# A two-layer graph network on one core: every block as pairs of 128x64 tiles, a ring of 17, and another order in rows 4 to 2

## The edit

Two-product blocks are issued as two pairs of 64-wide tiles per tile of `adj`, in place of two 128-wide ones, and so are the node products, the first self product and the counts. `cat` keeps two parts in place of three, and the ring has 17 slots. In the steps of rows 4 to 2 of the second sweep the two kinds of block alternate one by one. In the second normalisation the product takes the rectified, centred values, and the factor `rstd` is multiplied in afterwards by VectorE (`scale_tiles`), which replaces two copies on ScalarE. Some small steps are placed elsewhere.

```diff
-RING = 15
+RING = 17
-W3 = 3 * F
+TILES = (0, F)
...
     while single or double:
-        blocks += single[:2] + double[:2]
-        single, double = single[2:], double[2:]
+        blocks += single[:1] + double[:1]
+        single, double = single[1:], double[1:]
     return blocks + [(r - 1, r)]
...
-        cat = sb("cat", [P, NB * KT, W3])
+        cat = sb("cat", [P, NB * KT, 2 * F])
...
-            def apart(pair, fresh):
-                one, two = first(pair), second(pair, fresh)
+            def both(pair, fresh=False, one_fresh=None):
+
+                one = first(pair, fresh if one_fresh is None else one_fresh)
+                two = second(pair, fresh)
 
                 def emit(col, n, s, k):
                     one(col, n, s, k)
                     return two(col, n, s, k)
-                return emit
-
-            def both(pair, fresh=False):
-                def emit(col, n, s, k):
-                    tile_mm(pair[0][:, :], weights_of(col, k, 0, 2 * F), n, s, 0, fresh and k == 0)
-                    return tile_mm(pair[1][:, :], weights_of(col, k, F, 3 * F), n, s, 1, fresh and k == 0)
                 return emit
...
             def to_nodes(src, weights):
                 for m in range(QT):
-                    mm = nc.tensor.matmul(prod[:, m * P:(m + 1) * P], src[:, m * P:(m + 1) * P], weights,
-                                          start=True, stop=True, skip_group_check=True)
+                    for t in TILES:
+                        mm = nc.tensor.matmul(prod[t:t + F, m * P:(m + 1) * P], src[:, m * P + t:m * P + t + F], weights,
+                                              start=True, stop=True, skip_group_check=True)
                 mm.then_inc(prod_done, 1)
...
                 for k in range(KT):
-                    mm = nc.tensor.matmul(prod[:, place(k):place(k) + 1], tally_bf[:, k * P:(k + 1) * P], ones[:, :],
-                                          start=True, stop=True, skip_group_check=True)
+                    for t in TILES:
+                        mm = nc.tensor.matmul(prod[t:t + F, place(k):place(k) + 1],
+                                              tally_bf[:, k * P + t:k * P + t + F], ones[:, :],
+                                              start=True, stop=True, skip_group_check=True)
                 mm.then_inc(counts_done, 1)
...
+                nc.vector.tensor_scalar(node[:, :], centred[:, :], 0.0, None, ALU.max).then_inc(h_ready, 1)
...
+            def scale_tiles(r):
+
+                q = LAST - r
+                dve.wait_ge(rstd_ready, NB + q + 1)
+                dve.wait_ge(prod_done, 2 * NB + q + 1)
+                nc.vector.tensor_tensor(cat_part(r, 0), by_tile(prod), spread(rstd[:, :]), ALU.mult).then_inc(scaled, 1)
...
-                act.wait_ge(prod_done, 2 * NB + q + 1)
-                keep_cat(r, 0)
-                keep_cat(r, 2 * F)
```

More of the change, by code:

```diff
@@ L183, in gnn_program @@
         y_ready = sem("y_ready")
+        scaled = sem("scaled")
         counted = sem("counted")
@@ L304, in prepare_products @@
                     pe.wait_ge(self_kept, i)
-                    pe.wait_ge(cat_kept, 2 * i)
-                nc.tensor.matmul(side[0][:, :], w0x, feat_t[:, :], start=True, stop=True, skip_group_check=True)
+                    pe.wait_ge(cat_kept, i)
+                for t in TILES:
+                    nc.tensor.matmul(side[0][t:t + F, :], w0x[:, t:t + F], feat_t[:, :], start=True, stop=True,
+                                     skip_group_check=True)
                 to_nodes(feat_t, w0a)
@@ L313, in x1_products @@
                 pe.wait_ge(act_ready, row + 1)
-                pe.wait_ge(cat_kept, 2 * NB + row)
+                pe.wait_ge(cat_kept, NB + row)
                 pe.wait_ge(self_kept, NB + 2 * row)
@@ L325, in own_part @@
             def own_part(row):
-                pe.wait_ge(cat_kept, 2 * NB + row + 1)
+                pe.wait_ge(cat_kept, NB + row + 1)
                 stream((0, row, row), second(banks[row % 3], row == 0))
@@ L332, in x2_turn @@
                 if r == LAST:
-                    pe.wait_ge(cat_kept, 3 * NB)
+                    pe.wait_ge(cat_kept, 2 * NB)
                 turn(act_t)
@@ L345, in g2_product @@
                     pe.wait_ge(count_read, NB - r)
-                pe.wait_ge(cat_kept, 3 * NB + 2 * (LAST - r))
+                pe.wait_ge(scaled, LAST - r)
                 to_nodes(feat_t, w3[:, :])
             def g2_kept(r):
-                pe.wait_ge(cat_kept, 3 * NB + 2 * (NB - r))
+                pe.wait_ge(scaled, NB - r)
             def down_column(down, col, between={}):
@@ L410, in _ @@
                     ahead = {1: lambda: prepare_turn(i + 2), 3: lambda: prepare_products(i + 2)}
-                pe.wait_ge(cat_kept, 2 * i + 1 if i < 2 else 2 * (i + 1))
+                pe.wait_ge(cat_kept, i + 1)
                 stream((0, 0, col), first(acc[0], i == 0), ahead)
@@ L425, in _ @@
                     elif (r, col) == (1, 0):
-                        emit = apart(pair, True)
+                        emit = both(pair, True, one_fresh=False)
                     else:
@@ L448, in _ @@
             pe.wait_ge(agg2_kept, 2 * LAST)
-            stream((1, LAST - 1, LAST), second(one, True), {1: lambda: x2_turn(LAST)})
+            stream((1, LAST - 1, LAST), second(one, True), {2: lambda: x2_turn(LAST)})
             stream((1, LAST - 2, LAST), second(two, True),
-                   {2: lambda: h2_turn(LAST), 3: lambda: g2_product(LAST)})
+                   {1: lambda: h2_turn(LAST), 2: lambda: g2_product(LAST)})
             g2_kept(LAST)
@@ L493, in _ @@
                         if (row, col) == (6, 1):
-                            between = {3: lambda: h2_turn(0)}
-                        if (row, col) == (7, 1):
-                            between = {1: lambda: g2_product(0)}
+                            between = {1: lambda: h2_turn(0), 3: lambda: g2_product(0)}
                         down_column(row, col, between)
@@ L583, in y_and_norm @@
                 dve.wait_ge(y_ready, 2 * q + 2)
-                norm_first(NB + q, nodes_of(r))
+                i, src = NB + q, nodes_of(r)
+                nc.vector.tensor_reduce(total[:, :], src, AX.X, ALU.add).then_inc(norm_step, 1)
+                dve.wait_ge(norm_step, 6 * i + 1)
+                nc.vector.tensor_scalar(negmean[:, :], total[:, :], -1.0 / F, None, ALU.mult).then_inc(norm_step, 1)
+                dve.wait_ge(norm_step, 6 * i + 2)
+                nc.vector.tensor_tensor(by_tile(centred), src, spread(negmean[:, :]), ALU.add).then_inc(norm_step, 1)
+                dve.wait_ge(norm_step, 6 * i + 3)
+                nc.vector.tensor_scalar(node[:, :], centred[:, :], 0.0, None, ALU.max).then_inc(h_ready, 1)
+                nc.vector.tensor_tensor(by_tile(square), by_tile(centred), by_tile(centred), ALU.mult).then_inc(norm_step, 1)
+                dve.wait_ge(norm_step, 6 * i + 4)
+                nc.vector.tensor_reduce(sqsum[:, :], by_tile(square), AX.X, ALU.add).then_inc(norm_step, 1)
+                dve.wait_ge(norm_step, 6 * i + 5)
+                nc.vector.tensor_scalar(var[:, :], sqsum[:, :], 1.0 / F, EPS, ALU.mult, ALU.add).then_inc(norm_step, 1)
+            def scale_tiles(r):
[3 more added lines that the diff above has]
+                nc.vector.tensor_tensor(cat_part(r, 0), by_tile(prod), spread(rstd[:, :]), ALU.mult).then_inc(scaled, 1)
             def take_column(down, col):
@@ L597, in add_bias @@
             def add_bias(r):
-                dve.wait_ge(cat_kept, 3 * NB + 2 * (NB - r))
+                dve.wait_ge(scaled, NB - r)
                 nc.vector.tensor_tensor(by_tile(biased[r % 2]), cat_part(r, 0),
@@ L653, in _ @@
             y_and_norm(LAST)
-            norm_last(NB)
-            count((1, LAST - 1, LAST))
+            count((1, LAST - 1, LAST), (0,))
+            scale_tiles(LAST)
+            count((1, LAST - 1, LAST), (1, 2, 3))
             take_counts(LAST)
@@ L658, in _ @@
             y_and_norm(LAST - 1)
-            norm_last(NB + 1)
             take_counts(LAST - 1)
+            scale_tiles(LAST - 1)
             count((1, LAST - 2, LAST))
@@ L667, in _ @@
             take_column(LAST - 1, LAST - 1)
-            norm_last(NB + 2)
             take_counts(LAST - 2)
             take_column(LAST, LAST - 1)
-            count((1, LAST - 3, LAST - 1))
+            count((1, LAST - 3, LAST - 1), (0, 1))
+            scale_tiles(LAST - 2)
+            count((1, LAST - 3, LAST - 1), (2, 3))
             count((1, LAST - 3, LAST - 2))
@@ L679, in _ @@
                         take_column(2, 2)
-                        norm_last(NB + LAST - 1)
                         take_counts(1)
@@ L683, in _ @@
                         take_column(row, col)
+                        if i == 2:
+                            scale_tiles(1)
                     elif i == 0:
@@ L686, in _ @@
                         y_and_norm(r)
-                        count((1, row, col), (1,))
```

(20 more changed lines are left out.)

## What the kernel has to compute

```python
deg = max((adj != 0).sum(-1), 1) ** -0.5
h = relu(layernorm(x))
for k in range(2):                                   # products 1 and 2
    h = tanh(concat([adj @ h, h], 1) @ W0[k])
x = x + h
h = relu(layernorm(x))
x = x + relu((h - deg[:, None] * (adj @ h)) @ W1 + b)    # product 3
```

## The kernel as it stood

| | |
|---|---|
| median of 3 runs | 1419.84 us (1418.87 to 1419.99) |
| the profiled execution's own time | 1418.87 us |
| its span in the trace | 1417.0 us |
| TensorE busy | 1399.0 us (99%) |
| VectorE busy | 765.7 us (54%) |
| ScalarE busy | 79.9 us (6%) |
| TensorE's granted clock, of full speed | 1.00 |
| moved by DMA | 542.07 MB, mean 383 GB/s |
| DMA from 40 to 320 us / 600 to 780 us / 1200 to 1290 us | 417 / 299 / 421 GB/s |
| chain that ended last | PE 95%, DMA 4% |

### Its profile

One profiled execution on the slowest core, in us unless ns is written; L12 is line 12 of the kernel. 1 busy time (PEld: TensorE's weight loads), 2 busy tenths in 40 slices (PEclk: granted clock), 3 DMA queues, 4 the chain that ended last, 5 costly groups with the idle time before them and its releaser, 6 DMA issues.

```text
span 1417.0 us, 12149 instructions
## 1 busy us (share of the span) xinstructions
PE 1399.0 (99%) x4944; PEld 549.8 (39%) x4944; DVE 765.7 (54%) x770; ACT 79.9 (6%) x135; POOL 40.3 (3%) x25
## 2 busy tenths in 40 slices
PE   6999999999999999999999999999999999999998
PEld 3433333433433343444433444344343333333333
DVE  5323533634925384965955976738357514645234
ACT  2210000000000000000011011000000000000000
POOL 2100000000000000000000000000000000000020
PEclk9999999999999999999999999999999999999999
DMA  9999999999988996973977798989989999999998
GB/s 367 420 421 422 421 421 422 421 396 396 421 368 324 408 422 253 422 306 145 423 310 301 312 421 355 412 343 403 403 333 410 411 422 421 420 421 422 419 422 343
DMA packets 77144, 542.07 MB, mean 383 GB/s; under 512 B 9376, under 2 KB 9632, under 8 KB 11552
## 3 DMA queue, kind: packets, MB, share of 16 engines
q1 hardware_dynamic: 76176, 541.10, 92.8%
q10 hardware_dynamic: 912, 0.20, 0.1%
HBM read 539.16 MB, written 2.10 MB: 382 GB/s over the span
## 4 chain that ended last, share of the span: by engine, by line
PE 95%; DMA 4%; DVE 0%; ACT 0%; POOL 0%; issue 0%; POOLq 0%
PE acc L224 61%; PE side L224 29%; DMA ring<-in_adj 4%; PE turned L276 2%; PE prod L282 1%; PE side L306 1%; PE turned L316 1%; PE acc L392 1%; DMA xres<-in_x 0%; PE prod L291 0%; POOL rstd L807 0%; DVE pre L573 0%; DVE act_t L525 0%; DVE pre L515 0%; DVE centred L513 0%
## 5 line engine op out<-in xcount | busy, mean ns | idle before, releaser
L224 PE MATMUL acc<-ring,cat 128*128 128x512 f32 (+1 forms) x2784 | 920.1, 596 | 2.3 <-DMA ring<-in_adj 1.7
L539 DVE SCALAR_TENSOR_TENSOR tally<-ring,tally 128x1024 uint8<-128x1024 f32 x504 | 617.2, 1225 | 91.8 <-DMA ring<-in_adj 60.6
L224 PEld LDWEIGHTS acc<-ring,cat 128*128 128x128 f32 (+1 forms) x2784 | 359.5, 164 | 529.3 <-issue 520.5
L224 PE MATMUL side<-ring,cat 128*64 128x512 f32 (+1 forms) x1696 | 423.7, 595 | 0.4 <-DMA ring<-in_adj 0.4
L224 PEld LDWEIGHTS side<-ring,cat 128*64 128x64 f32 (+1 forms) x1696 | 144.0, 144 | 262.2 <-issue 258.1
L595 DVE TENSOR_TENSOR partial<-partial,side 128x512 f32<-128x512 f32 x34 | 23.3, 686 | 154.4 <-PE side L224 154.4
L807 POOL TENSOR_TENSOR rstd<-var,minus_half 128x8 f32<-128x8 f32 x16 | 28.9, 1808 | 1307.3 <-DVE var L519 1307.3
L573 DVE TENSOR_TENSOR pre<-acc,partial 64x512 f32<-64x512 f32 x16 | 11.0, 689 | 86.0 <-PE acc L224 85.7
L561 DVE TENSOR_TENSOR partial<-acc,partial 64x512 f32<-64x512 f32 x10 | 6.9, 689 | 87.3 <-PE acc L224 87.1
L536 DVE TENSOR_SCALAR tally<-ring 128x1024 uint8<-128x1024 f32 x8 | 5.6, 694 | 66.2 <-DMA ring<-in_adj 66.1
L764 ACT ACTIVATE act_t<-pre 128x512 f32<-128x512 f32 x8 | 5.0, 629 | 571.8 <-DVE pre L553 571.8
(11 more groups left out here) (60 smaller groups left out, 202.1 us busy)
## 6 DMA issues: line engine op xcount, KB each, us to landing
ring<-in_adj SPq DMA_DIRECT2D x512, 1024.0 KB, 14.4
xres<-in_x SPq DMA_DIRECT2D x8, 256.0 KB, 16.0
out<-xres SPq DMA_DIRECT2D x7, 256.0 KB, 18.3
out<-xres SPq DMA_DIRECT2D x2, 128.0 KB, 1.7
w<-in_w ACTq DMA_DIRECT2D x6, 16.0 KB, 9.0
w<-in_w ACTq DMA_DIRECT2D x2, 32.0 KB, 6.8
bias<-in_b ACTq DMA_DIRECT2D x1, 32.0 KB, 12.0
```

Source lines behind the costliest of these rows:

```text
L224: return nc.tensor.matmul(out, weights, ring[:, n % RING, s, half * HALF:(half + 1) * HALF], start=start, stop=False, skip_group_check=True)
L539: nc.vector.scalar_tensor_tensor(out=tally[:, row], in0=tile_in, scalar=0.0, in1=tally[:, row], op0=ALU.not_equal, op1=ALU.add).then_inc(c ...
```

## Measured

New time over old: 1.0017, so close to no change.

| | before | after |
|---|---|---|
| median of 17 runs each | 1419.99 us | 1422.28 us |
| range | 1418.87 to 1420.79 | 1420.36 to 1424.94 |
| the profiled execution's own time, its span | 1418.87, 1417.0 us | 1423.13, 1421.3 us |
| TensorE busy | 1399.0 us | 1391.4 us |
| mean granted clock | 1.00 | 0.996 |

The ratio is 1.0017 (95% interval 1.001 to 1.0023): slightly slower, where 8 us less had been forecast.

A forecast was written before the change was run, and what follows sets the result against it. The prediction took TensorE, busy 99% of the span, to bound the kernel wherever the change acts. It summed 1419.8 - 9.4 + 2.7 - 2 + 1 = 1412 us, range 1407 to 1417.

The forecast's parts named there:

- The price of a change of shape: Between one-product and two-product blocks: each round trip costs about 0.36 us; about 26 after 200 us go, 9.4 us removed.
- The rival of the forecast: In the 51 two-product blocks: narrow products cost 0.88 us a pair, not 0.858; +18 us, so 1430 us; slower 0.07.
- The sum for TensorE: On TensorE: 9.4 us of round trips removed, 2.7 added by transposes interrupting pairs, about 2 given back by node products and counts.
- The step that failed: In the normalisation: the prediction said it was not waited for, and gave it no term in the sum.
- The term for the tail: At the kernel's end: an estimated 1 us lost where the faster TensorE meets the transfers, although 17 slots give more depth.
- The order: In the sequence of blocks: the new order only moves blocks, with no term in the sum.

## Review

### Why the prediction was wrong

The main cause of the measured outcome is a new wait. The change has VectorE multiply `rstd` into a node product after TensorE has formed it, and for row 6 it places this ahead of three blocks of counting. VectorE, which takes its steps in the order of its program, stood there for 9.69 us. The counts of row 5 came 4.8 us later than in the old kernel, to a TensorE that was 3.6 us earlier; TensorE idled 7.46 us for them, and its clock fell to 0.50, which stretched what followed by 3.1 us. With that one line moved behind the first of the three counts the kernel took 1411.4 us instead of 1422.3. With such a wait put into the old kernel, and nothing else, it took 1429.8 us instead of 1420.2. So the change consists of a gain of about 9 us and a loss of about 11.

- **The price of a change of shape held.** The forecast took 0.36 us for each round trip between 128-wide tiles and pairs. After the change a two-product block and a one-product block take 13.73 + 6.87 us where they took 13.93 + 7.02, which is 0.35 less. The Trainium skill, "TensorEngine Tiling (Array Packing)", Key Properties, says that changing the tiling mode drains TensorE; the trace agrees in so far as a change of shape costs time, 0.35 us for the round trip, and no run here shows that a drain is the reason.
- **Narrow products did not get dearer.** The rival of the forecast, 0.88 us a pair in place of 0.858, did not happen: sixteen pairs take 13.73 us, 0.858 each.
- **The sum for TensorE held.** The forecast had 9.4 us removed, 2.7 added by transposes among pairs, and 2 given back by node products and counts as pairs, which makes 8.7. Without the new wait TensorE reached the last block 8.1 us earlier than before (1396.03 against 1404.14 us), and the whole kernel was 8.8 us faster, against the 8 us forecast. At 202 us it was 1.0 us behind, so from there on it gained 9.1 us; the three terms were not measured one by one.
- **The step that failed** is the sentence that the normalisation was not waited for, which put its cost at nothing where the runs showed 10.9 us. The sentence was true of the kernel before, and the forecast took it over to the kernel after, without asking what the moved steps wait for. In the diff `scale_tiles` waits for the product, and the changed kernel calls it for row 6 ahead of a count. VectorE was busy for 54% of the whole span, but in the stretch of the old kernel that matters here, from 790 to 820 us, it was busy 26.4 of 30 us, and its counts came 2 us before TensorE needed them, of which the cast took 1. A wait of 9.7 us could not fit, not even with VectorE free 5.5 us sooner.
- **The term for the tail held, but only with the deeper ring.** The forecast set 1 us for transfers at the end and gave the two added slots no price. With the new wait removed and 17 slots TensorE waited 0.2 us there; in the changed kernel as it stands, 1.29 us. With the pairs put into the old kernel alone, ring of 15, TensorE was 2.7 us ahead at the last block, and the kernel still took 1421.6 us. With all of the change, the wait removed and the ring at 15, the kernel took 1418.3 us, with 5.5 us of waits for transfers after 1150 us. The two slots are a condition of the gain, worth 7 us here.
- **The order** only moves blocks, as the forecast said: with the wait removed the kernel took 1411.2 us with the old order of rows 4 to 2 and 1411.4 with the new one.

### What to carry to other kernels

When a change moves a step from one in-order engine to another, write down what that step waits for at its new place, and what stands behind it in the queue; the busy share over the whole span says nothing about the slack there, the time between the last producer and its consumer does. When the bounding engine gets faster, check the end of the kernel for the next limit: here the old ring covered the old speed without a wait at the end, but with the faster kernel nearly all of the gain was waited for there (1418.3 us against 1419.5 for the old kernel measured beside it). A kernel that comes out even may hold a gain and a loss of the same size, and one moved line can separate them.

### What the runs showed of the hardware

An idle stretch of TensorE cost more than itself here. After the engine had stood from 814.8 us on, the granted clock was 0.58 from 818 to 820 us and 0.50 from 820 to 828 us, well past the end of the wait at 822.2 us; 16 records took 6.54 us there and 3.63 us in the run without the wait. The Trainium skill, "TensorE: Matmul & The Clock Gate", Part 1, gives 1.2 GHz for an idle engine and 2.4 GHz for a busy one; the two levels of this trace, 0.50 and 1.00 of full speed, agree.

Waits of the same kind do not always bring it down. With the pairs alone, waits of 0.55, 1.37 and 0.49 us in the last block came with a clock of 0.50 from 1408 to 1412 us; with the ring of 15 in the changed kernel, the profiled run had waits of up to 1.37 us in the same place and the clock stayed at 1.00 until 1412 us. Those two kernels (ten runs each) and the changed one (17 runs) also spread over 3.1 to 4.9 us from run to run; the changed one with the wait removed, the same with the old order, and the old one with a wait put in spread over 1.0 to 1.3 us, in four runs each. With the ring of 15 the five runs at a mean granted clock of 1.000 took 1416.1 to 1418.2 us and the five below it 1418.5 to 1421.0. The clock goes with this spread, then, but no run isolates it as the cause.
